# Softmax weights and column numbers in a PSUM bank, and end sums in the transposes' bank, in the edge pass of a graph network

### Which function is being tuned?

```python
scores = jnp.einsum('ehd,ehd->eh', q[dst], k[src]) * scale
m = jax.ops.segment_max(scores, dst, num_segments=n)
ex = jnp.exp(scores - m[dst])
z = jax.ops.segment_sum(ex, dst, num_segments=n)
attn = ex / z[dst]
agg = jax.ops.segment_sum(attn[:, :, None] * v[src], dst, num_segments=n)
```

### What was edited?

Three things are done. The column numbers are copied once into a new PSUM bank, and ScalarE's exponential writes the softmax weights into the same bank, and a second time beside the rows in SBUF, for the sums; the selection and the value product read them from the bank, so the selection of a group's first pair waits for the weights. The end sums no longer have a bank of their own: they go to the bank of the two transposes, one group later, and wait for the maxima of the group after to have been read. Gathers, table loads and stores of ends still wait for the same end sums.

```diff
-WEAVE = (("product", 0), ("late", 2), ("score", 0), ("up", 0), ("product", 1), ("top", 0), ("late", 3),
-         ("score", 1), ("weigh", 0), ("product", 2), ("tail", 0), ("score", 2), ("product", 3), ("tail", 1),
+WEAVE = (("product", 0), ("late", 2), ("score", 0), ("up", 0), ("product", 1), ("top", 0), ("late", 3), ("ends", 0),
+         ("score", 1), ("weigh", 0), ("product", 2), ("tail", 0), ("ends", 1), ("score", 2), ("product", 3), ("tail", 1),
          ("score", 3), ("turn", 0))
-ACT_WEAVE = (("late", 2), ("weigh", 0), ("late", 3), ("tail", 0), ("tail", 1))
+ACT_WEAVE = (("late", 2), ("weigh", 0), ("late", 3), ("ends", 0), ("tail", 0), ("ends", 1), ("tail", 1))
...
+        pse = turned[:, P + G * H:P + G * H + QC]
         psa = ps("sums", [P, SUMS * BANKED])
-        pse = ps("end_sums", [P, 512])
+        apart = ps("apart", [P, 512])
+        cols = apart[:, 0:P]
+        weight = apart[:, P:P + G * H]
...
-            if what == "late":
+            if what in ("late", "ends"):
                 return later(turn, -2) if begun >= 2 else None
...
+            v.tensor_copy(cols, keep["cols"][:, :]).then_inc(s_clear, 1)
...
-                    dve_p.tick(v.tensor_tensor(sel[:, at:at + 2, :], bc(keep["cols"][:, :].unsqueeze(1), [P, 2, P]),
+                    if m == 0:
+                        act_p.wait(dve, turn, "weights")
+                    dve_p.tick(v.tensor_tensor(sel[:, at:at + 2, :], bc(cols.unsqueeze(1), [P, 2, P]),
                                                bc(tab[:, turn[0], 2 * m:2 * m + 2, 0:1], [P, 2, P]),
                                                ALU.is_equal), turn, f"sel{m}")
-                    if m == 0:
-                        act_p.wait(dve, turn, "weights")
                     values = kv[:, turn[0], 2 * m:2 * m + 2, D:KV].rearrange("p j (h d) -> p j h d", h=H)
                     dve_p.tick(v.tensor_tensor(values, values,
-                                               bc(kv[:, turn[0], 2 * m:2 * m + 2, KV:KV + H].unsqueeze(3), [P, 2, H, DH]),
+                                               bc(weight[:, 2 * m * H:2 * (m + 1) * H]
+                                                  .rearrange("p (j h) -> p j h", h=H).unsqueeze(3), [P, 2, H, DH]),
                                                ALU.mult), turn, f"value{m}")
...
                     elif what == "turn":
+                        if begun >= 2:
+                            act_p.wait(pe, later(turn, -2), "ends1", beside=s_clear)
                         dve_p.wait(pe, turn, f"score{PAIRS - 1}", beside=s_clear)
...
+                elif what == "ends":
+                    if m:
+                        act_p.wait(pe, turn, "ends0")
+                    else:
+                        dve_p.wait(pe, after or later(turn, 1), "maxima")
+                        if not earliest:
                             act_p.wait(pe, later(turn, -1), "ends1")
...
+                    act_p.tick(s.activation(weight, below[:, :], ACT.Exp, scale=SCALE), turn, "weights")
                     act_p.tick(s.activation(kv[:, turn[0], :, KV:KV + H], below[:, :].rearrange("p (j h) -> p j h", h=H),
-                                            ACT.Exp, scale=SCALE), turn, "weights")
+                                            ACT.Exp, scale=SCALE), turn, "weights_kv")
```

More of the change, by code:

```diff
@@ L472, in is_first @@
     return turn[1] is None and turn[0] == 0 and turn[2] == 0
-CLEARED = 3
+CLEARED = 4
 def values_of(nc, engine, ap, most):
@@ L542, in edge_pass @@
         pe_p.begin([f"q{m}" for m in range(PAIRS)] + ["score_t", "max_t"]
-                   + [f"sums{j}" for j in range(HALF)] + ["ends0"] + [f"sums{j}" for j in range(HALF, G)] + ["ends1"])
-        act_p.begin(["weights"] + [f"acc{j}" for j in range(HALF)] + ["ends0"]
-                    + [f"acc{j}" for j in range(HALF, G)] + ["ends1"])
+                   + [f"sums{j}" for j in range(G)] + ["ends0", "ends1"])
+        act_p.begin(["weights", "weights_kv"] + [f"acc{j}" for j in range(G)] + ["ends0", "ends1"])
         def fill(sems, depth, turn):
@@ L689, in _ @@
             v.memset(blank[:, :], 0.0).then_inc(s_clear, 1)
-            v.memset(pse[:, :], 0.0).then_inc(s_clear, 1)
+            v.memset(turned[:, :], 0.0).then_inc(s_clear, 1)
+            v.tensor_copy(cols, keep["cols"][:, :]).then_inc(s_clear, 1)
             dve.wait_ge(s_clear, CLEARED)
@@ L836, in body, with rest @@
                         rest(owner_of(what, turn, begun), what, m, places, is_first(owner_of(what, turn, begun)))
-            def rest(turn, what, m, places, earliest=False):
+            def rest(turn, what, m, places, earliest=False, after=None):
                 lane = turn[0] % 2
@@ L850, in rest @@
                         act_p.wait(pe, later(turn, -1), f"acc{G - 1}")
+                    if m == 0:
+                        act_p.wait(pe, turn, "weights_kv")
                     for j in (2 * m, 2 * m + 1):
@@ L853, in rest @@
                                            start=False, stop=True, skip_group_check=True), turn, f"sums{j}")
[L854 to L859, removed]
-                            act_p.wait(pe, later(turn, -1), "ends1")
[L861 to L865, removed]
+                elif what == "ends":
[4 more added lines that the diff above has]
+                        if not earliest:
+                            act_p.wait(pe, later(turn, -1), "ends1")
+                    for q in range(HALF):
+                        j = m * HALF + q
+                        mm = t.matmul(pse[32 * q:32 * q + 2, :], tab[:, turn[0], j, 2:4], kv[:, turn[0], j, D:ROW],
+                                      start=True, stop=True)
+                    pe_p.tick(mm, turn, f"ends{m}")
             for bank in range(SUMS):
@@ L872, in _ @@
             groups_of(pe, body)
-            rest(later(LAST_TURN, -1), "late", 2, {})
+            before = later(LAST_TURN, -1)
+            rest(before, "late", 2, {})
             rest(LAST_TURN, "top", 0, {})
-            rest(later(LAST_TURN, -1), "late", 3, {})
-            for m in range(PAIRS):
+            rest(before, "late", 3, {})
+            rest(before, "ends", 0, {})
+            rest(LAST_TURN, "tail", 0, {})
+            rest(before, "ends", 1, {})
+            for m in range(1, PAIRS):
                 rest(LAST_TURN, "tail", m, {})
+            rest(LAST_TURN, "ends", 0, {}, after=LAST_TURN)
+            rest(LAST_TURN, "ends", 1, {})
         @block.scalar
@@ L920, in rest @@
                         act_p.tick(s.copy(psa[:, bass.ds(spent, QC)], blank[:, :]), turn, f"acc{j}")
[L921 to L927, removed]
+                elif what == "ends":
+                    pe_p.wait(act, turn, f"ends{m}")
+                    if turn[0] % 2 == 0 and m == 0:
+                        room_for_ends(turn)
+                    act_p.tick(s.copy(ends[:, turn[0] // 2, 2 * lane + m, :], pse), turn, f"ends{m}")
             def body(turn, begun=4, end=False):
@@ L937, in _ @@
             places = {}
-            rest(later(LAST_TURN, -1), "late", 2, places)
+            before = later(LAST_TURN, -1)
+            rest(before, "late", 2, places)
             rest(LAST_TURN, "weigh", 0, places)
-            rest(later(LAST_TURN, -1), "late", 3, places)
-            for m in range(2):
-                rest(LAST_TURN, "tail", m, places)
+            rest(before, "late", 3, places)
+            rest(before, "ends", 0, places)
+            rest(LAST_TURN, "tail", 0, places)
+            rest(before, "ends", 1, places)
+            rest(LAST_TURN, "tail", 1, places)
             for m in range(2, PAIRS):
                 rest(LAST_TURN, "tail", m, {})
+            for m in range(2):
+                rest(LAST_TURN, "ends", m, {})
             act_p.wait(act, (3, None, GROUPS // 4 - 1), f"acc{G - 1}")
```

### What does the profiler show before the change?

One profiled execution on the slowest core, in us unless ns is written; L12 is line 12 of the kernel. 1 busy time (PEld: TensorE's weight loads), 2 busy tenths in 40 slices (PEclk: granted clock), 3 DMA queues, 4 the chain that ended last, 5 costly groups with the idle time before them and its releaser, 6 DMA issues. The chain is left out here.

```text
span 4464.4 us, 82525 instructions
## 1 busy us (share of the span) xinstructions
PE 3671.8 (82%) x17048; PEld 2430.6 (54%) x17048; DVE 3232.8 (72%) x7299; ACT 1682.2 (38%) x4755; POOL 2074.2 (46%) x1938
## 2 busy tenths in 40 slices
PE   1777889888888857999988888888888758888488
PEld 1444555555555534777765555555555437777477
DVE  4777989889998865555548888898898765666501
ACT  0111555555555521222214555555555402222021
POOL 2113777777777730000007777777777600000022
PEclk8998999999999978999999999999999979999699
DMA  4224777777777731111117777777777512222011
GB/s 73 85 87 138 219 219 219 215 211 218 215 215 211 214 105 31 50 59 59 59 47 223 213 213 212 213 217 213 211 218 211 171 56 71 75 80 83 20 50 39
DMA packets 357835, 640.43 MB, mean 143 GB/s; under 512 B 107756, under 2 KB 199982, under 8 KB 357595
## 3 DMA queue, kind: packets, MB, share of 16 engines
q0 software_dynamic: 140144, 457.44, 34.7%
q1 hardware_dynamic: 217610, 182.03, 13.8%
HBM read 570.14 MB, written 69.95 MB: 143 GB/s over the span
## 5 line engine op out<-in xcount | busy, mean ns | idle before, releaser
L673 POOL DMA_INDIRECT edge_kv<-kv,edge_idx x1664 | 1872.8, 1125 | 541.0 <-issue 429.4
L852 PE MATMUL edge_sums<-edge_kv,edge_sel 128*128 128x272 f32 x3328 | 980.3, 417 | 144.1 <-ACT edge_sums L920 116.1
L805 PE MATMUL edge_q<-qc,edge_spread 128*128 x3328 | 921.2, 400 | 157.6 <-DVE edge_kv L715 131.3
L919 ACT COPY acc<-edge_sums x1664 | 642.7, 386 | 868.2 <-PE edge_sums L852 709.2
L805 PEld LDWEIGHTS edge_q<-qc,edge_spread 128*128 128x128 f32 x3328 | 581.7, 192 | 429.5 <-issue 371.9
L852 PEld LDWEIGHTS edge_sums<-edge_kv,edge_sel 128*128 128x128 f32 x3328 | 567.1, 190 | 441.5 <-issue 361.4
L715 DVE TENSOR_TENSOR edge_kv<-edge_kv,edge_q 128x512 f32<-128x512 f32 x832 | 564.0, 678 | 234.2 <-DMA edge_kv<-kv,edge_idx 225.2
L920 ACT COPY edge_sums<-edge_blank 128x272 f32 x1664 | 658.1, 395 | 0.0
L764 DVE TENSOR_TENSOR edge_kv<-edge_kv 128x512 f32<-128x512 f32 x832 | 564.1, 678 | 0.4 <-ACT edge_kv L909 0.4
L722 DVE TENSOR_REDUCE edge_score<-edge_kv 128x16 f32<-128x512 f32 x832 | 559.1, 672 | 0.2
L758 DVE TENSOR_TENSOR edge_sel<-cols,edge_tab 128x256 f32<-128x256 f32 x832 | 340.7, 409 | 0.0
(11 more groups left out here) (367 smaller groups left out, 3966.3 us busy)
## 6 DMA issues: line engine op xcount, KB each, us to landing
edge_rel<-step_rel SPq DMA_DIRECT2D x208, 256.0 KB
edge_kv<-kv,edge_idx POOLq DMA_INDIRECT x1664, 3.9
edge_flags<-step_flags SPq DMA_DIRECT2D x416, 32.0 KB
picked<-last_picked SPq DMA_DIRECT2D x25, 513.0 KB
kv<-first_kv_out SPq DMA_DIRECT2D x25, 512.0 KB
kv<-middle_kv_out SPq DMA_DIRECT2D x25, 512.0 KB
end_rows<-edge_ends SPq DMA_DIRECT2D x416, 8.5 KB
h<-first_h SPq DMA_DIRECT2D x25, 256.0 KB
```

What stands on the lines that cost most here:

```text
L673: nc.gpsimd.indirect_dma_start(kv[:, turn[0], j, 0:KV], None, dram["kv"], bass.IndirectOffsetOnAxis(ap=idx[:, turn[0], j:j + 1], axis=0)). ...
L805: mm = t.matmul(psq[m % QBUFS][:, j % 2, :], spread[:, turn[0] % 2, j * P:(j + 1) * P], qc[:, bass.ds(at[j % 2], D)], start=True, stop=True)
L852: pe_p.tick(t.matmul(psa[:, bass.ds(place[j % 2], QC)], sel[:, j, :], kv[:, turn[0], j, D:ROW], start=False, stop=True, skip_group_check=T ...
L919: s.copy(acc[:, bass.ds(at, QC)], psa[:, bass.ds(bank, QC)])
```

### How long did it take before?

| what | value |
|---|---|
| median of 3 runs | 4467.76 us (4458.5 to 4477.77) |
| the profiled execution | 4466.08 us, span 4464.4 us |
| TensorE matmul, busy | 3671.8 us (82%) |
| VectorE busy | 3232.8 us (72%) |
| GpSimd busy | 2074.2 us (46%) |
| ScalarE busy | 1682.2 us (38%) |
| indirect gathers of the edge pass (L673) | 1664, 1872.8 us, 1125 ns each |

### What was expected?

Gather issue on GpSimd was taken to set the edge pass's pace; afterwards VectorE would bound nearly equally. Groups falling from 11.53 to 10.75 us save 208 x 0.78 = 162 us, giving 4305 us, range 4240 to 4385.

### Did it help?

New time over old: 0.9704, so faster.

The changed kernel takes 4337.1 us (median of 8 runs) against 4468.18 us for the kernel before: a ratio of 0.9704, 95% interval 0.9689 to 0.972, 131 us less. The forecast was 4305 us, with a range of 4240 to 4385.

What follows compares the result with a forecast made beforehand.

Steps and rivals of the forecast that it cites:

- The main cause: Edge pass: VectorE operations with both inputs in SBUF hold back gathers, whose issue sets the pace; mean 1.126 to 0.98 us.
- reading from PSUM costs VectorE nothing: Selection and value product: one input moved to PSUM need not lengthen them; product and value product both took 0.67 us.
- The new bound: Edge pass after the change: VectorE's 10.39 us bounds nearly equally with gathers' 10.3, TensorE close behind; waits leave 10.75 us.
- The size: Both layers' edge passes: 208 groups, each 0.78 us shorter, from 11.53 to 10.75 us, save 162 us.
- The other side: Edge pass: end sums' and selection's new waits stall TensorE and VectorE over 1.2 us a group, 4500 us; slower 0.03.
- The later release of the gathers: Edge pass: gathers, released by the later end sums, still keep over a group of lead.

### Why was the prediction right, and where it was wrong?

**The main cause was right: VectorE operations with two inputs in SBUF held up the issue of the gathers, and the gathers set the pace of the edge pass.** Read in a window inside the first layer's edge pass, 520 to 1500 us, the gathers that began under the selection took 1.549 us before and those under the value product 1.212 us on average; with one input of each in PSUM both take 0.947 us. With both inputs put back in SBUF, and all else of the change kept, the kernel took 4464.67 us, the time of before (ratio 0.9988, 0.996 to 1.0015). The mean of all gathers in that window fell from 1.127 to 0.995 us; I had put it at 0.98. What keeps it above the unhindered 0.947 is the second scan (1.129 us) and the spread (1.226). I had named both as left, but the spread has a single tensor input in SBUF, so two inputs in SBUF are not the only thing that holds a gather.

The Trainium skill has the same rule: on the page SBUF — State Buffer, section "Who interferes with whom", a VectorE instruction with two SBUF inputs contends with a GpSimd instruction that reads SBUF, because its second input comes through the interface that both share. The trace agrees: with one of the second scan's two inputs moved to PSUM as well, the gathers under it went from 1.129 to 0.948 us.

**That reading from PSUM costs VectorE nothing was right**: the value product took 678 ns before and 673 after, the selection 409 and 408.

**The new bound was wrong.** I said that VectorE's 10.39 us of work would bound a group of eight gathers nearly equally with the gathers, TensorE close behind, and that waits would leave 10.75 us. The length came out at 10.70 us, but not for that reason: half the value product taken away (85 us less VectorE work in the 980 us of the window) left the time at 4337.2 us, and VectorE only waited longer for TensorE's second transpose, 126.2 us instead of 53.8. With TensorE's main sums cut to half their columns the kernel took 4244.11 us and a group 10.25 us. So the pace after the change is that of TensorE's stream of instructions as it is ordered here. In the window it was busy 897.0 us; the rest it was idle, mostly before these matmuls of the changed kernel:

```profile
L860 PE MATMUL edge_sums<-edge_kv,edge_sel 128*128 128x272 f32 x1461 | 422.2, 411 | 23.0 <-ACT edge_sums L935 21.2
L809 PE MATMUL edge_q<-qc,edge_spread 128*128 x1464 | 405.8, 400 | 54.7 <-issue 33.4 <-DVE edge_score L725 21.3
```

How much of the pace is TensorE's own work, and how much its waits for ScalarE's copies (21.2 us) and VectorE's scores (21.3 us), is not shown, as shorter sums also reach ScalarE earlier. This is also where the rest of the gathers' gain went: they are 216 us shorter in all, but from a mean of about 1.05 us downwards a shorter gather buys almost nothing. With only the column numbers back in SBUF the kernel took 4330.41 us, with only the weights back 4336.8 us.

**The size was off by 31 us (162 us forecast against 131): the group of before was put too long, and what is lost at the edges of the passes was left out.** I took 11.53 us for a group before, from a window that ran from 500 to 1600 us; the first layer's gathers had ended before that. The last start of a gather in the first layer, before and after, is the second time in these rows (of different stretches):

```profile
L673 POOL DMA_INDIRECT edge_kv<-kv,edge_idx x412: 942/947/2491, 999.1 to 1589.6; - x138
```

```profile
L675 POOL DMA_INDIRECT edge_kv<-kv,edge_idx x760: 940/946/1477, 499.3 to 1514.3; - x190
```

Read inside the gathers a group took 11.45 us, so the steady saving is 208 x 0.75 = 156 us: the group of before was put 17 us too long over the 208 groups, and the group after, 10.70 instead of 10.75 us, gave 10 of them back. The larger loss is at the edges, as the starts of the last copy of each edge pass and of the aggregation in the last node pass show, before, then after:

```profile
L1520 DVE TENSOR_TENSOR last_agg<-acc,last_zm x25: 691/693/694, 3662.6 to 4134.8; 128x512 f32 x20, 128x512 f32<-128x512 f32 x5
L947 ACT COPY acc<-edge_sums x2: 399/399/399, 1615.6 to 3556.3; 128x272 f32<-128x272 f32 x2
```

```profile
L1538 DVE TENSOR_TENSOR last_agg<-acc,last_zm x25: 691/693/694, 3528.5 to 4010.9; 128x512 f32 x20, 128x512 f32<-128x512 f32 x5
L965 ACT COPY acc<-edge_sums x2: 392/392/392, 1551.3 to 3421.7; 128x272 f32<-128x272 f32 x2
```

From the first layer's last gather to its last copy went 26.0 us before (1589.6 to 1615.6) and 37.0 after, and in the second layer 25.4 and 35.7: the gathers run further ahead, and what is left behind them has still to be worked off. That is 21 us which my sum put at nothing. At the end of the second edge pass the profiled execution is 134.6 us ahead (3556.3 to 3421.7). In its last node pass, whose code the change doesn't touch, it then loses 10.2 us (472.2 against 482.4 us between the first and last aggregation); the granted clock there was 0.96, and 0.98 before. In the end the two profiled executions are 122.3 us apart, the medians 131. Why the clock was lower in that stretch stays open, but it was no single accident: with both inputs back in SBUF the stretch took 472.5 us and with the weights alone back 472.1, while with the column numbers alone back it took 478.4, with the scan's result in PSUM too 482.5, with half the value product 480.5 and with half the columns of the main sums 476.5.

**The other side was rightly held unlikely.** I had named stalls by the end sums' new wait and the selection's earlier wait for the weights. With those waits in place and both inputs back in SBUF the kernel was as fast as before; in the changed kernel the selection waited 1.6 us in the whole run for the weights. The later release of the gathers did no harm that shows either: GpSimd waits 41.6 us in the window for the end sums, but VectorE doesn't wait for gathered rows there.

### What carries over to other kernels?

Where an engine issues gathers back to back, look at how far their durations differ and at what VectorE runs when the long ones begin: here a mean of 1.13 us over a floor of 0.95 came from single long holds, of up to 0.9 us under a selection, and not from gathers that were all slower. Moving one of two SBUF inputs of those operations to a PSUM bank removed the hold here and cost the operation nothing (the value product took 673 ns, 678 before); it needs a bank that can be freed. Before counting the gain, find the next bound by taking work away from each engine in turn; busy shares (VectorE 94%, TensorE 92%) named the wrong one here, and a cut takes away work only if the engine's busy time falls with it: leaving out three of four narrow matmuls that run side by side took nothing from TensorE.

### What did the runs show of the hardware that was not expected?

- Matmuls with two stationary columns, written to four different groups of 32 partitions, run side by side: eight instructions took 0.64 us on TensorE and two took 0.62 us.
- The hold of a gather spans operations that follow each other: under a selection followed at once by a value product, both with two SBUF inputs, it took up to 1.83 us before; with only the column numbers in SBUF, so that the hold ends with the selection, at most 1.20 us.
- The spread, which has a single tensor input, bf16 in SBUF, also holds gathers (1.226 us on average in the changed kernel, against 0.947 under the reduction). Why it does is not shown.
